# A vision block on one core: the bias products of the patch embedding move between its last two chunks, with ten warm-ups ahead and the weights' low parts on GpSimd

## The chip, the core and the metric

The kernel runs as one program on one core of a Trainium2 chip. The metric is the device time of one execution in microseconds (us). The engines that the text speaks of are TensorE (PE, matrix products), VectorE (DVE), ScalarE (ACT), GpSimd (POOL) and SyncE (SP, which here only issues transfers). They run at the same time, each in the order of its own instructions, and wait for each other by semaphores.

## The reference

512 tokens (32 images of 16 patches) of width 256 go through a patch embedding, one attention layer and one layer of 32 experts with a shared expert:

```python
h = einsum('bnp,dp->bnd', patches, W) + b          # 768 -> 256
h = h + attention(layernorm(h))                    # 16 heads of 64, causal, 16 tokens a sequence
h = h + experts(layernorm(h))                      # router, top 6 of 32, shared expert
```

The change is in the first line alone: patches (512 x 768) times W (768 x 256), plus the bias b, in float32.

## The kernel before, in words

Every float32 product is made of three: each operand is split into a high part (rounded to the type fp32r) and a low part (the rest), and hi\*hi, lo\*hi and hi\*lo are added in PSUM. ACT makes the high parts by a copy (`split_hi`, L895), DVE or POOL the low parts by a subtraction of the high part from the whole (`tt` at L1241 on DVE, `split_lo` at L1141 on POOL).

The embedding's 768 inputs come in KP = 6 chunks of 128. For each chunk SP issues one transfer of patches (`xp`, 256 KB) and one of weights (`w_tok`, 128 KB); ACT makes `xp_hi` and `wt_hi`; DVE makes `xp_lo` and `wt_lo`. These four tiles lie in memory that attention uses later, and the trace names them by that memory: **`xp_hi` appears as o_hi, `xp_lo` as o_lo, `wt_hi` as wu_hi, `wt_lo` as wu_lo**. PE multiplies them for NT = 4 tiles of 128 tokens, each in its own PSUM bank (named score_ps): 12 products of 256 columns a chunk (L492). Chunks 0 to 3 go chunk by chunk over all four tiles; the last two go tile by tile, so that tile 0 is done first.

Ahead of the chunks PE runs six warm-up products of zeros (`keep_warm`, L478), then eight bias products (a row of ones times `b_hi`, L486, and times `b_lo`, L489), which open the four sums, and one more warm-up.

Behind the embedding comes the first layer norm, tile by tile: DVE takes statistics of tile t (L1280, L1257), ACT the root (L915), DVE normalises to `xn` (L1265), PE transposes it (L515), ACT splits it (`xt_hi`, L895). ACT's order there is fixed by hand: the table load of the root (L908), high part of the first half of the value weights (`wv_hi`), root of tile 0, high part of the first half of the query weights (`wqk_hi`), root of tile 1, copy of `h` of tile 0 (L926), `xt_hi` of tile 0, and so on. POOL makes the low parts of the value, query and key weights in that order. Then PE runs the value products (L532), the query and key products (L555) and attention. Nothing in this kernel starts at a set time: after the first transfers every step is released by an earlier one.

SP's first transfers are the bias row `b_tok` (L378), the experts' bias `e_bias` spread over 128 partitions (L379), the twelve of the chunks, then those of the value, query and key weights in halves, constants and small rows.

Of the kernel before, what the change touches and what calls it, by code (L numbers as in the profile page):

```python
# [14 lines left out]
P = 128  # L15
F32 = mybir.dt.float32
F32R = mybir.dt.float32r
I32 = mybir.dt.int32
ALU = mybir.AluOpType
# [32 lines left out]
def vit_block(nc, xp_d, w_tok_d, b_tok_d, wq_d, wk_d, wv_d, wu_d, bu_d, router_d, ebias_d, experts_d,  # L52
# [28 lines left out]
    with ExitStack() as ctx:  # L81
# [3 lines left out]
        def sem(name):  # L85
            return ctx.enter_context(nc.semaphore(name))
# [158 lines left out]
        b_hi_ok = sem("b_hi_ok")  # L245
        b_lo_ok = sem("b_lo_ok")
        tok_hi_ok = sem("tok_hi_ok")
        tok_lo_ok = sem("tok_lo_ok")
        early_ok = sem("early_ok")
        early_mm = sem("early_mm")  # L250
        sel_ok = sem("sel_ok")
# [123 lines left out]

        @block.sync
        def _(sp):
            sp.dma_start(b_tok[:, :], b_tok_d).then_inc(bias_in, 16)  # L378
            sp.dma_start(e_bias[:, :], ebias_d.broadcast_to([P, E])).then_inc(ebias_in, 16)  # L379
            for c in range(KP):  # L380
                sp.dma_start(xp[:, c * T:(c + 1) * T], xp_d[c]).then_inc(patches_in[c], 16)
                sp.dma_start(w_tok[:, c, :], w_tok_d[c]).then_inc(w_tok_in[c], 16)

            def load_columns(i, w, half):
                cols = slice(half * BANK, (half + 1) * BANK)
                sp.dma_start(stage3[:, i, :, cols], w[:, :, cols].rearrange("k p n -> p k n")
                             ).then_inc(w_in[i][half], 16)
# [4 lines left out]
            load_columns(2, wk_d, 0)  # L392
            load_columns(0, wv_d, 1)
            sp.dma_start(bias_col[:, :], ebias_d.rearrange("o e -> e o")).then_inc(ebias_in, 16)
            load_columns(1, wq_d, 1)
            load_columns(2, wk_d, 1)
            sp.dma_start(b_u[:, :], bu_d.broadcast_to([P, D])).then_inc(small_in, 16)
# [3 lines left out]
                sp.wait_ge(w_lo_v[half], 1)  # L401
            sp.dma_start(wu_raw, wu_d.rearrange("g p n -> p g n")).then_inc(wu_in, 16)

            sp.wait_ge(tok_lo_ok, 2 * KP)

            def load_weights(e, b):
                sp.dma_start(raw[:, b, :], experts_d[bass.ds(e, 1)].rearrange("e p n -> (e p) n")
# [67 lines left out]
        def _(pe):  # L475
            def keep_warm(count, bank):
                for _ in range(count):
                    pe.matmul(banks[bank], warm[:, 0:P], warm[:, :], start=True, stop=True)  # L478

            pe.wait_ge(warm_ok, 1)  # L480
            keep_warm(6, 7)

            pe.wait_ge(b_hi_ok, 1)
            pe.wait_ge(one_ok, 2)
            for t in range(NT):
                pe.matmul(banks[t][:, 0:D], one_r[:, :], b_hi[:, :], start=True, stop=False)  # L486
            pe.wait_ge(b_lo_ok, 1)
            for t in range(NT):
                pe.matmul(banks[t][:, 0:D], one_r[:, :], b_lo[:, :], start=False, stop=False)  # L489
            keep_warm(1, 7)  # L490
            def patch_product(c, p, t):
                return pe.matmul(banks[t][:, 0:D], (xp_hi, xp_lo, xp_hi)[p][:, c, t * P:(t + 1) * P],  # L492
                                 (wt_hi, wt_hi, wt_lo)[p][:, c, :], start=False, stop=(c == KP - 1 and p == 2))

            for c in range(KP - 2):
                pe.wait_ge(tok_hi_ok, 2 * c + 2)
                for p in range(3):
                    if p == 1:
                        pe.wait_ge(tok_lo_ok, 2 * c + 1)
                    if p == 2:  # L500
                        pe.wait_ge(tok_lo_ok, 2 * c + 2)
                    for t in range(NT):
                        patch_product(c, p, t)
            for t in range(NT):
                for c in range(KP - 2, KP):
                    pe.wait_ge(tok_hi_ok, 2 * c + 2)
                    pe.wait_ge(tok_lo_ok, 2 * c + 2)
                    for p in range(3):
                        mm = patch_product(c, p, t)
                mm.then_inc(tok_mm, 1)  # L510

            def transpose_tile(nth, t, bank):
# [380 lines left out]
        def _(act):  # L893
            def split_hi(dst, src, done):
                nc.scalar.activation(dst, src, ACT.Copy).then_inc(done, 1)  # L895

            act.wait_ge(bias_in, 16)
            split_hi(b_hi[:, :], b_tok[:, :], b_hi_ok)
            act.wait_ge(one_ok, 1)
            split_hi(one_r[:, :], one_row[:, :], one_ok)  # L900
            for c in range(KP):
                act.wait_ge(patches_in[c], 16)
                split_hi(xp_hi[:, c, :], xp3[:, c, :], tok_hi_ok)
                act.wait_ge(w_tok_in[c], 16)
                split_hi(wt_hi[:, c, :], w_tok[:, c, :], tok_hi_ok)
# [231 lines left out]
        def _(pool):  # L1137
# [6 lines left out]
                ins = pool.memset(w[:, :, :].bitcast(F32), 0.0)  # L1144
            ins.then_inc(rt_zero, 1)
            pool.memset(before_b[:, P:T], 1.0).then_inc(before_ok, 1)

            def low_columns(i, half, dst, src, hi, done):
                pool.wait_ge(hi, half + 1)
# [76 lines left out]
        def _(dve):  # L1226
# [17 lines left out]
            dve.memset(one_row[:, :], 1.0).then_inc(one_ok, 1)  # L1244
            dve.memset(eps_col, LN_EPS).then_inc(eps_ok, 1)
            done(dve.memset(corr[:, :, E:], OUTDONE))
            dve.wait_ge(b_hi_ok, 1)
            tt(b_lo[:, :], b_tok[:, :], b_hi[:, :].bitcast(F32), ALU.subtract).then_inc(b_lo_ok, 1)
            for c in range(KP):
                dve.wait_ge(tok_hi_ok, 2 * c + 1)  # L1250
                tt(xp_lo[:, c, :], xp3[:, c, :], xp_hi[:, c, :].bitcast(F32), ALU.subtract).then_inc(tok_lo_ok, 1)
                dve.wait_ge(tok_hi_ok, 2 * c + 2)
                tt(wt_lo[:, c, :], w_tok[:, c, :], wt_hi[:, c, :].bitcast(F32), ALU.subtract).then_inc(tok_lo_ok, 1)

            def summary(nth, t):
                need(stat[nth, t])
# [369 lines left out]
```

## Time and profile before

| what | us |
|---|---|
| median of 3 runs | 147.87 (147.43 to 148.08) |
| the profiled execution: its time | 148.47 |
| the profiled execution: its span | 146.5 |

The span is from the first to the last instruction of the profile; 1.97 us of the profiled execution's time lie around it. All times inside the program below count from the span's start. A row of the timeline gives start, length, engine, line, operation, what it writes and reads, and how often it stands there in a row; in brackets the engine's idle time before it and who ended it. "PEld" is TensorE's weight load, "SPq" an issue of a transfer by SP.

### The profile page before, as it was taken

The page shows a single profiled execution, that of the slowest core. Times are in us where ns is not written, and L with a number is a line of the kernel's source. Part 1 is how long each engine was busy: PE and PEld are TensorE (multiplying, and loading weights), DVE is VectorE, ACT ScalarE, POOL GpSimd, SP SyncE. Part 2 cuts the span into 40 slices and gives each one's busy share as a digit, 9 for nine tenths or more (in the row PEclk, how much of TensorE's full clock was granted, in tenths as well). Part 3 has the DMA queues.
Part 4 walks back from the last instruction along what each step waited for, and adds up shares of the span by engine and source line. Part 5 has one row for each costly group of instructions (what it writes and reads, how often), then busy time and mean ns, then how long its engine had stood idle before and what let it go on. Part 6 is the DMA issues. An engine that isn't in the chain of part 4 may idle for free. (4 is left out here: it accounts for less than half of the span.)

```text
span 146.5 us, 2702 instructions
## 1 busy us (share of the span) xinstructions
PE 139.4 (95%) x918; PEld 108.0 (74%) x920; DVE 94.2 (64%) x235; ACT 76.0 (52%) x151; POOL 59.0 (40%) x63
## 2 busy tenths in 40 slices
PE   6999999789999999999989999999999999999991
PEld 2899876577877877877879996777745688858680
DVE  2384779945689599999995297178546753325520
ACT  5588589534344474565615616575625455431612
POOL 7001755682074466456460006833443905320200
PEclk9999999999999999999999999999999999999999
DMA  2999940049900000000898600240124270000003
GB/s 25 348 365 359 397 147 0 2 156 390 384 4 0 2 0 4 0 0 0 239 304 309 229 4 4 51 164 0 10 101 125 91 182 16 4 0 0 0 9 143
DMA packets 8962, 16.74 MB, mean 114 GB/s; under 512 B 1233, under 2 KB 3154, under 8 KB 8946
## 3 DMA queue, kind: packets, MB, share of 16 engines
q1 hardware_dynamic: 8946, 16.55, 33.6%
q8 instruction: 8, 0.13, 0.4%
q14 instruction: 8, 0.07, 0.2%
HBM read 15.96 MB, written 0.59 MB: 113 GB/s over the span
## 5 line engine op out<-in xcount | busy, mean ns | idle before, releaser
L1141 POOL TENSOR_TENSOR ex_lo<-xp,ex_hi 128x512 fp32r<-128x512 f32 (+1 forms) x16 | 17.5, 1107 | 24.0 <-ACT ex_hi L895 24.0
L1340 DVE SCALAR_TENSOR_TENSOR sc<-score_ps,consts 32x256 f32<-32x256 f32 x32 | 13.5, 421 | 7.2 <-PE score_ps L568 6.7
L1379 DVE STREAM_TRANSPOSE p_t<-pn 32x256 f32<-32x256 f32 x32 | 13.9, 434 | 0.4
L555 PE MATMUL bank<-xt_hi,wqk_hi 128*128 128x512 f32 x32 | 13.4, 420 | 0.0
L555 PE MATMUL bank<-xt_hi,wqk_lo 128*128 128x512 f32 x32 | 12.7, 398 | 0.0
L555 PE MATMUL bank<-xt_lo,wqk_hi 128*128 128x512 f32 x32 | 12.6, 394 | 0.0
L998 ACT ACTIVATE q_t<-bank 128x512 f32<-128x512 f32 x8 | 4.8, 598 | 14.2 <-PE bank L555 11.2
L1141 POOL TENSOR_TENSOR wqk_lo<-stage,wqk_hi 128x1024 fp32r<-128x1024 f32 x4 | 9.6, 2392 | 6.2 <-ACT wqk_hi L895 6.2
L1141 POOL TENSOR_TENSOR o_lo<-stage,o_hi 128x512 fp32r<-128x512 f32 x6 | 7.7, 1287 | 6.9 <-ACT o_hi L895 6.9
L895 ACT ACTIVATE ex_hi<-xp 128x512 fp32r<-128x512 f32 (+1 forms) x16 | 7.9, 517 | 3.9 <-PE bank L723 3.1
L568 PE MATMUL score_ps<-k_t,q_t 64*128 64x128 f32 x128 | 9.3, 285 | 0.0
L568 PEld LDWEIGHTS score_ps<-k_t,q_t 64*128 64x128 f32 x128 | 7.8, 187 | 2.0 <-issue 2.0
L895 ACT ACTIVATE hm_hi<-stage 128x512 fp32r<-128x512 f32 x8 | 5.1, 633 | 7.7 <-DVE stage L1241 7.6
L1178 POOL TENSOR_TENSOR pn<-pr,ri 128x256 f32<-128x256 f32 x7 | 4.3, 616 | 11.3 <-DVE ri L1370 11.3
L576 PE MATMUL bank<-p_t,v_sb 128*64 128x128 f32 x128 | 8.8, 279 | 0.1
L576 PEld LDWEIGHTS bank<-p_t,v_sb 128*64 128x64 f32 x128 | 6.8, 136 | 2.4 <-issue 1.8
L1241 DVE TENSOR_TENSOR hm_lo<-stage,hm_hi 128x512 fp32r<-128x512 f32 x8 | 6.8, 856 | 2.6 <-ACT hm_hi L895 2.6
L1141 POOL TENSOR_TENSOR wu_lo<-stage,wu_hi 128x256 fp32r<-128x256 f32 x8 | 6.6, 820 | 2.9 <-ACT wu_hi L895 2.9
L555 PEld LDWEIGHTS bank<-xt_hi,wqk_hi 128*128 128x128 f32 x32 | 6.0, 187 | 1.9
L555 PEld LDWEIGHTS bank<-xt_hi,wqk_lo 128*128 128x128 f32 x32 | 6.0, 188 | 1.4
L698 PE MATMUL score_ps<-xt_hi,ex_hi 128*128 128x512 f32 x16 | 6.9, 433 | 0.0
L1141 POOL TENSOR_TENSOR xt_lo<-stage,xt_hi 128x256 fp32r<-128x256 f32 x2 | 1.5, 731 | 13.6 <-ACT xt_hi L895 13.6
(238 smaller groups left out, 380.2 us busy)
## 6 DMA issues: line engine op xcount, KB each, us to landing
light_w<-expert_weights SPq DMA_DIRECT2D x10, 384.0 KB, 4.4
xp<-expert_weights SPq DMA_DIRECT2D x8, 384.0 KB, 4.4
xp<-patches_t SPq DMA_DIRECT2D x6, 256.0 KB, 4.1
stage<-w_v SPq DMA_DIRECT2D x2, 512.0 KB, 7.0
stage<-w_q SPq DMA_DIRECT2D x2, 512.0 KB, 7.9
stage<-w_k SPq DMA_DIRECT2D x2, 512.0 KB, 9.0
stage<-w_u SPq DMA_DIRECT2D x1, 1024.0 KB, 5.3
stage<-combine_rows SPq DMA_DIRECT2D x4, 256.0 KB, 3.2
```

The costliest lines, as they stand in the source:

```text
L555: mm = pe.matmul(banks[bank], ws, xs, start=(i == 0), stop=(i == 3 * KD - 1))
L568: mm = pe.matmul(score_ps[g % 2][:, (a * NT + t) * P:(a * NT + t + 1) * P], q_t[rows, g % 2, t * P:(t + 1) * P], k_t[rows, g % 2, t * P:(t ...
L576: mm = pe.matmul(banks[bank][HEAD * a:HEAD * (a + 1), t * P:(t + 1) * P], v_sb[:, t, (2 * g + a) * HEAD:(2 * g + a + 1) * HEAD], p_t[:, g ...
L698: mm = pe.matmul(bank, ws, xs, start=(i == 0), stop=(i == 3 * KD - 1))
L895: nc.scalar.activation(dst, src, ACT.Copy).then_inc(done, 1)
L998: nc.scalar.activation(q_t[:, g % 2, :], banks[6], ACT.Copy).then_inc(q_ok, 1)
L1141: pool.tensor_tensor(dst, src, hi.bitcast(F32), ALU.subtract).then_inc(done, 1)
L1178: pool.tensor_tensor(pn[:, :, :], pr[:, g % 2], ri[:, :].unsqueeze(2).broadcast_to([P, A8, BLOCK]), ALU.mult).then_inc(pn_ok, 1)
L1241: return dve.tensor_tensor(out, a, b, op)
L1340: ins = dve.scalar_tensor_tensor(out=sc[part, g % 2], in0=src[part, :, part], scalar=SCORE_SCALE, in1=mask8[part], op0=ALU.mult, op1=ALU.add)
L1379: ins = dve.transpose(p_t[rows, g % 2, :, rows], pn[rows, :])
```

## The change

Five things move, all ahead of the first layer norm:

- PE: ten warm-ups in place of six and one; the eight bias products leave the start, and stand in pairs between chunk 4 and chunk 5 of each token tile. The first patch product of each tile now opens its sum.
- POOL makes `wt_lo` of all six chunks; DVE keeps `xp_lo`. The one semaphore `tok_lo_ok` becomes two.
- SP: `b_tok` is issued behind the transfers of chunk 1, `e_bias` behind those of the value weights' second half and `bias_col`.
- ACT makes `b_hi` ahead of chunk 3, DVE makes `b_lo` ahead of chunk 4.

```diff
@@ sync
-            sp.dma_start(b_tok[:, :], b_tok_d).then_inc(bias_in, 16)
-            sp.dma_start(e_bias[:, :], ebias_d.broadcast_to([P, E])).then_inc(ebias_in, 16)
             for c in range(KP):
+                if c == 2:
+                    sp.dma_start(b_tok[:, :], b_tok_d).then_inc(bias_in, 16)
                 sp.dma_start(xp[:, c * T:(c + 1) * T], xp_d[c]).then_inc(patches_in[c], 16)
                 sp.dma_start(w_tok[:, c, :], w_tok_d[c]).then_inc(w_tok_in[c], 16)
...
             sp.dma_start(bias_col[:, :], ebias_d.rearrange("o e -> e o")).then_inc(ebias_in, 16)
+            sp.dma_start(e_bias[:, :], ebias_d.broadcast_to([P, E])).then_inc(ebias_in, 16)
             load_columns(1, wq_d, 1)
...
-            sp.wait_ge(tok_lo_ok, 2 * KP)
+            sp.wait_ge(xp_lo_ok, KP)
+            sp.wait_ge(wt_lo_ok, KP)
@@ tensor
-            keep_warm(6, 7)
-
-            pe.wait_ge(b_hi_ok, 1)
-            pe.wait_ge(one_ok, 2)
-            for t in range(NT):
-                pe.matmul(banks[t][:, 0:D], one_r[:, :], b_hi[:, :], start=True, stop=False)
-            pe.wait_ge(b_lo_ok, 1)
-            for t in range(NT):
-                pe.matmul(banks[t][:, 0:D], one_r[:, :], b_lo[:, :], start=False, stop=False)
-            keep_warm(1, 7)
+            keep_warm(10, 7)
...
-                                 (wt_hi, wt_hi, wt_lo)[p][:, c, :], start=False, stop=(c == KP - 1 and p == 2))
+                                 (wt_hi, wt_hi, wt_lo)[p][:, c, :], start=(c == 0 and p == 0),
+                                 stop=(c == KP - 1 and p == 2))
...
+            pe.wait_ge(b_hi_ok, 1)
+            pe.wait_ge(one_ok, 2)
+            pe.wait_ge(b_lo_ok, 1)
             for t in range(NT):
                 for c in range(KP - 2, KP):
                     pe.wait_ge(tok_hi_ok, 2 * c + 2)
-                    pe.wait_ge(tok_lo_ok, 2 * c + 2)
+                    pe.wait_ge(xp_lo_ok, c + 1)
+                    pe.wait_ge(wt_lo_ok, c + 1)
                     for p in range(3):
                         mm = patch_product(c, p, t)
+                    if c == KP - 2:
+                        for b_part in (b_hi, b_lo):
+                            pe.matmul(banks[t][:, 0:D], one_r[:, :], b_part[:, :], start=False, stop=False)
                 mm.then_inc(tok_mm, 1)
@@ scalar
-            act.wait_ge(bias_in, 16)
-            split_hi(b_hi[:, :], b_tok[:, :], b_hi_ok)
...
             for c in range(KP):
+                if c == KP // 2:
+                    act.wait_ge(bias_in, 16)
+                    split_hi(b_hi[:, :], b_tok[:, :], b_hi_ok)
@@ gpsimd
             pool.memset(before_b[:, P:T], 1.0).then_inc(before_ok, 1)
+            for c in range(KP):
+                pool.wait_ge(tok_hi_ok, 2 * c + 2)
+                split_lo(wt_lo[:, c, :], w_tok[:, c, :], wt_hi[:, c, :], wt_lo_ok)
@@ vector
-            dve.wait_ge(b_hi_ok, 1)
-            tt(b_lo[:, :], b_tok[:, :], b_hi[:, :].bitcast(F32), ALU.subtract).then_inc(b_lo_ok, 1)
             for c in range(KP):
+                if c == KP - 2:
+                    dve.wait_ge(b_hi_ok, 1)
+                    tt(b_lo[:, :], b_tok[:, :], b_hi[:, :].bitcast(F32), ALU.subtract).then_inc(b_lo_ok, 1)
                 dve.wait_ge(tok_hi_ok, 2 * c + 1)
                 tt(xp_lo[:, c, :], xp3[:, c, :], xp_hi[:, c, :].bitcast(F32), ALU.subtract).then_inc(xp_lo_ok, 1)
-                dve.wait_ge(tok_hi_ok, 2 * c + 2)
-                tt(wt_lo[:, c, :], w_tok[:, c, :], wt_hi[:, c, :].bitcast(F32), ALU.subtract).then_inc(tok_lo_ok, 1)
```

PE's order at the program's start, before (the names o_hi, o_lo, wu_hi, wu_lo are those of the four split tiles, as said above):

```order
L478 MATMUL bank<-warm 128x512 x6
L486 MATMUL score_ps<-b_hi,one_r 128x256 x4
L489 MATMUL score_ps<-b_lo,one_r 128x256 x4
L478 MATMUL bank<-warm 128x512
L492 MATMUL score_ps<-wu_hi,o_hi 128x256 x4
```

PE's order in the changed kernel, from its chunk 3 (the last that goes over all tiles) to the end of tile 0; ahead of it stand ten warm-ups and chunks 0 to 2 only:

```order
L487 MATMUL score_ps<-wu_hi,o_hi 128x256 x4
L487 MATMUL score_ps<-wu_hi,o_lo 128x256 x4
L487 MATMUL score_ps<-wu_lo,o_hi 128x256 x4
L487 MATMUL score_ps<-wu_hi,o_hi 128x256
L487 MATMUL score_ps<-wu_hi,o_lo 128x256
L487 MATMUL score_ps<-wu_lo,o_hi 128x256
L512 MATMUL score_ps<-b_hi,one_r 128x256
L512 MATMUL score_ps<-b_lo,one_r 128x256
L487 MATMUL score_ps<-wu_hi,o_hi 128x256
L487 MATMUL score_ps<-wu_hi,o_lo 128x256
L487 MATMUL score_ps<-wu_lo,o_hi 128x256
```

The two L512 rows are the pair of bias products, which each of the four tiles now has once, between its chunk 4 (three products) and its chunk 5 (three).

POOL's order around its first subtractions in the changed kernel, behind its memsets:

```order
L1150 MEMSET before_b 128x384
L1145 ISA
L1145 TENSOR_TENSOR wu_lo<-w_tok,wu_hi 128x256 [waits tok_hi_ok] x6
L1145 TENSOR_TENSOR wv_lo<-stage,wv_hi 128x2x512 [waits w_hi_v]
L1145 TENSOR_TENSOR wqk_lo<-stage,wqk_hi 128x2x512 [waits w_hi_q]
```

Before, the row of six is not there: the low part of the value weights (wv_lo) is POOL's first subtraction.

## Rows read from the trace of the kernel before

**Rows 1.** The page: busy time of the engines, share of the span.
```profile
PE 139.4 (95%) x918; PEld 108.0 (74%) x920; DVE 94.2 (64%) x235; ACT 76.0 (52%) x151; POOL 59.0 (40%) x63
```

**Rows 2.** The timeline: PE from its start to the end of tile 0.
```profile
1.18 2.74 PE L478 MATMUL bank<-warm 128*128 128x512 bf16 x6 [1.18 <-DVE warm L1243]
...
3.85 1.22 PE L486 MATMUL score_ps<-b_hi,one_r 1*128 1x256 f32 x4
...
6.16 1.22 PE L492 MATMUL score_ps<-wu_hi,o_hi 128*128 128x256 f32 x4
...
8.04 1.05 PE L492 MATMUL score_ps<-wu_lo,o_hi 128*128 128x256 f32 x4
...
8.89 1.05 PE L492 MATMUL score_ps<-wu_hi,o_hi 128*128 128x256 f32 x4
...
12.15 0.64 PE L492 MATMUL score_ps<-wu_hi,o_lo 128*128 128x256 f32 x4
...
12.62 0.64 PE L492 MATMUL score_ps<-wu_lo,o_hi 128*128 128x256 f32 x4
...
15.14 0.28 PE L492 MATMUL score_ps<-wu_lo,o_hi 128*128 128x256 f32 x1
```

**Rows 3.** The timeline: from the end of tile 0 to its split `xt_hi`.
```profile
13.17 1.04 ACT L895 ACTIVATE wv_hi<-stage 128x1024 fp32r<-128x1024 f32 x1
...
14.29 2.40 POOL L1141 TENSOR_TENSOR wv_lo<-stage,wv_hi 128x1024 fp32r<-128x1024 f32 x1 [10.90 <-ACT wv_hi L895]
...
15.46 0.43 DVE L1280 BATCH_NORM_STATS2 stats<-score_ps 128x6 f32<-128x256 f32 x1 [2.96 <-PE score_ps L492]
...
16.14 0.30 ACT L915 ACTIVATE std<-mv,eps_col 128x1 f32<-128x1 f32 x1 [1.93 <-DVE mv L1257]
...
16.35 1.04 ACT L895 ACTIVATE wqk_hi<-stage 128x1024 fp32r<-128x1024 f32 x1
...
18.07 0.38 ACT L895 ACTIVATE xt_hi<-bank 128x256 fp32r<-128x256 f32 x1
```

**Rows 4.** The timeline: the first transfers, and ACT's work on them.
```profile
0.72 0.36 SPq L378 DMA_DIRECT2D b_tok<-b_tok_row  x1
...
1.14 0.37 SPq L379 DMA_DIRECT2D e_bias<-expert_bias_row  x1
...
1.56 0.42 SPq L381 DMA_DIRECT2D xp<-patches_t  x1
...
2.23 0.42 ACT L895 ACTIVATE b_hi<-b_tok 1x256 fp32r<-1x256 f32 x1 [0.23 <-DMA b_tok<-b_tok_row]
...
5.17 0.63 ACT L895 ACTIVATE o_hi<-xp 128x512 fp32r<-128x512 f32 x1 [2.32 <-DMA xp<-patches_t]
...
11.76 1.28 ACT L908 ACT_TABLE_LOAD   x1
```

**Rows 5.** Windows: busy time by engine, PEclk the granted clock, DMA share, GB/s.
```profile
1.20:3.90 2.70, 2.70 (x7) 0.76 (x7) 0.49 (x4) 1.42 (x3) 2.18 (x4) 1.00 0.31 44
...
5.90:8.00 2.10, 2.10 (x10) 1.90 (x10) 2.03 (x5) 1.85 (x5) 0.00 (x0) 1.00 1.09 386
```

**Rows 6.** Groups and one tile: the subtractions, ns (POOL's: least, median, most).
```profile
L1241 DVE TENSOR_TENSOR o_lo<-xp,o_hi 128x512 fp32r<-128x512 f32 x6 | 4.2, 692 | 3.2 <-ACT o_hi L895 3.1
...
L1141 POOL TENSOR_TENSOR wu_lo<-stage,wu_hi x8: 724/824/919, 36.0 to 73.5; 128x256 fp32r<-128x256 f32 x8
```

**Rows 7.** The timeline: DVE beside a subtraction of POOL, later in the program.
```profile
21.60 2.40 POOL L1141 TENSOR_TENSOR wqk_lo<-stage,wqk_hi 128x1024 fp32r<-128x1024 f32 x1 [1.76 <-ACT wqk_hi L895]
...
23.10 0.95 DVE L1303 SCALAR_TENSOR_TENSOR tied<-e_bias,bias_col,consts 32x32 f32<-32x32 f32 x1
...
24.09 0.24 DVE L1306 SCALAR_TENSOR_TENSOR ahead<-e_bias,bias_col,tied 32x32 f32<-32x32 f32 x1
```

**Rows 8.** Landing of the query weights' first half, issued at 8.22 us.
```profile
DMA to landing us min/median/max: 7.0/7.0/7.0
```

**Rows 9.** DMA issues to 40 us: KB each, us to landing.
```profile
bias_col<-expert_bias_row SPq DMA_DIRECT2D x1, 0.1 KB, 8.2
```

More of the change, by code:

```diff
@@ L247, in vit_block @@
         tok_hi_ok = sem("tok_hi_ok")
-        tok_lo_ok = sem("tok_lo_ok")
+        xp_lo_ok = sem("xp_lo_ok")
+        wt_lo_ok = sem("wt_lo_ok")
         early_ok = sem("early_ok")
@@ L498, in _ @@
                     if p == 1:
-                        pe.wait_ge(tok_lo_ok, 2 * c + 1)
+                        pe.wait_ge(xp_lo_ok, c + 1)
                     if p == 2:
-                        pe.wait_ge(tok_lo_ok, 2 * c + 2)
+                        pe.wait_ge(wt_lo_ok, c + 1)
                     for t in range(NT):
                         patch_product(c, p, t)
+            pe.wait_ge(b_hi_ok, 1)
+            pe.wait_ge(one_ok, 2)
+            pe.wait_ge(b_lo_ok, 1)
             for t in range(NT):
@@ L506, in _ @@
                     pe.wait_ge(tok_hi_ok, 2 * c + 2)
-                    pe.wait_ge(tok_lo_ok, 2 * c + 2)
+                    pe.wait_ge(xp_lo_ok, c + 1)
+                    pe.wait_ge(wt_lo_ok, c + 1)
                     for p in range(3):
                         mm = patch_product(c, p, t)
+                    if c == KP - 2:
+                        for b_part in (b_hi, b_lo):
+                            pe.matmul(banks[t][:, 0:D], one_r[:, :], b_part[:, :], start=False, stop=False)
                 mm.then_inc(tok_mm, 1)
@@ L1246, in _ @@
             done(dve.memset(corr[:, :, E:], OUTDONE))
-            dve.wait_ge(b_hi_ok, 1)
-            tt(b_lo[:, :], b_tok[:, :], b_hi[:, :].bitcast(F32), ALU.subtract).then_inc(b_lo_ok, 1)
             for c in range(KP):
+                if c == KP - 2:
+                    dve.wait_ge(b_hi_ok, 1)
+                    tt(b_lo[:, :], b_tok[:, :], b_hi[:, :].bitcast(F32), ALU.subtract).then_inc(b_lo_ok, 1)
                 dve.wait_ge(tok_hi_ok, 2 * c + 1)
-                tt(xp_lo[:, c, :], xp3[:, c, :], xp_hi[:, c, :].bitcast(F32), ALU.subtract).then_inc(tok_lo_ok, 1)
-                dve.wait_ge(tok_hi_ok, 2 * c + 2)
-                tt(wt_lo[:, c, :], w_tok[:, c, :], wt_hi[:, c, :].bitcast(F32), ALU.subtract).then_inc(tok_lo_ok, 1)
+                tt(xp_lo[:, c, :], xp3[:, c, :], xp_hi[:, c, :].bitcast(F32), ALU.subtract).then_inc(xp_lo_ok, 1)
             def summary(nth, t):
```

## The prediction

> **What bounds the kernel now.** The page first: PE is busy for 95% of the span [rows 1], so the place of the change matters only if PE, or what PE waits for there, sets the time. The timeline of PE's start shows that it does, in two ways [rows 2]. PE never stands still from 1.18 us on, but its pace is not one: four patch products take 0.85 us (8.04 to 8.89), so 0.213 us for 256 columns, which is 1.2 GHz; four later ones take 0.47 us (12.15 to 12.62), 0.12 each, which is the 2.4 GHz level. Six warm-ups, eight bias products and a seventh warm-up fill 1.18 to 6.16, and the fast level is there only by 12.15 us, 6.0 us after the patch products began. The windows print a granted clock of 1.00 for the slow stretch too [rows 5]; here I trust the pace of the products.
>
> Then the way from tile 0 of the embedding into the layer norm [rows 3]. The last product of tile 0 starts at 15.14, DVE's statistics at 15.46 (they had waited 2.96 us for PE), ACT's root at 16.14 (idle 1.93 us, waiting for DVE), `wqk_hi` at 16.35, `xt_hi` of tile 0 at 18.07. ACT's order is fixed, so all of it hangs on the end of tile 0. The second input, `wv_lo`, is done at 14.29 + 2.40 = 16.69, ahead of `xt_hi`. Behind this point each step is released by an earlier one; I expect a shift here to reach the end of the span whole.
>
> Last the transfers [rows 4]. SP issues `b_tok` at 0.72, `e_bias` at 1.14 and the first patches at 1.56, which ACT begins on at 5.17 after 2.32 us of idling. From 1.20 to 3.90 the queue moved 44 GB/s, from 5.90 to 8.00 386 GB/s [rows 5]: the 128 small pieces of `e_bias` stand first in the queue, and little else moves.
>
> **The change, part by part.**
>
> *SP.* The first patches are issued 0.84 us earlier (1.56 to 0.72), the chunks from 2 on 0.42 us, since `b_tok` stands ahead of chunk 2. How much earlier they land no row shows. At least by the issue: ACT starts at 5.17 - 0.84 = 4.33. At most as fast as `b_tok`, used 1.51 us after its issue (0.72 to 2.23), plus 256 KB at 386 GB/s, 0.68 us: 2.9. I take 3.6, between them, as the small pieces are gone from the head of the queue. For the query weights' first half, issued at 8.22 and landed 7.0 later, at 15.2 [rows 8], the shift lies between 0.42 and the 1.57 of the first chunk (5.17 to 3.6): 13.65 to 14.8. I take 14.2.
>
> *ACT.* A chunk takes (11.76 - 5.17) / 6 = 1.10 us; from 3.6, with 0.42 for `b_hi`, the last is done near 10.6. `wv_hi` starts 1.41 behind that, as before (11.76 to 13.17), so it ends near 13, and POOL's `wv_lo` 2.4 later, at 15.4, if POOL is free by 13. Moving `b_hi` costs nothing that counts: DVE and POOL are the slower pair, as follows.
>
> *DVE and POOL.* A subtraction of 128x512 takes DVE 0.69; one of 128x256 takes POOL 0.72 to 0.92 [rows 6]. Side by side they would keep up with ACT's 1.10. But they do not run side by side everywhere: POOL's `wqk_lo` runs from 21.60 to 24.00, and DVE's small `tied`, begun at 23.10, ends at 24.05, after 0.95 us; its twin `ahead` takes 0.24 with POOL idle [rows 7]. The Trainium skill (SBUF — State Buffer, Who interferes with whom) says that a DVE instruction with two SBUF inputs and a GpSimd instruction that reads SBUF exclude each other for the whole instruction; the trace agrees with those 0.95 us. Taken strictly for `xp_lo` and `wt_lo`, 0.69 + 0.73 a chunk, that rule puts the last `wt_lo` at 13.05 and the gain at 1.8; the sum below goes by rows. Per chunk I count between 1.10 (no exclusion, ACT's pace) and 0.69 + 0.92 = 1.61 (strictly one after the other, POOL at its slowest). `tied` ended 0.05 after POOL and not 0.24, so a waiting instruction has its start behind it: 0.69 + 0.73 - 0.12 = 1.3 is what I take. First `wt_lo`: 3.6 + 0.63 (ACT) + 0.69 + 0.73 = 5.65; five more by 1.3, and 0.3 for `b_lo`: the last is done at 12.45 (bounds 11.4, that is ACT's 10.6 and one subtraction, and 14.0).
>
> *PE.* Ten warm-ups of 512 columns at 1.2 GHz, 0.427 each (six took 2.74 with the last one's tail), last from 1.18 to 5.45; by 3.6 + 1.1 the first chunk is ready, so PE has no gap and begins on patches at 5.45 instead of 6.16. From then on it is either fast at once: chunks 0 to 3, 48 products by 0.12, are done at 11.2; or fast from 8.0: twelve slow products, 36 fast ones, 12.3. Tile 0 now holds eight products instead of six: the pair of bias products adds 0.24 a tile, 0.96 in all, at 0.12 each (they have the same 256 columns), in place of the 1.7 us or so at the slow level ahead. Tile 0's chunk 5 waits for the last `wt_lo`, 12.45. Then pick-up 0.05, two products 0.24, and 0.32 from the last product's start to the statistics: 13.06. With a rise at 8.0 it is 12.3 + 0.84 + 0.32 = 13.46. Tiles 1 to 3 follow by 0.96, the last near 16, when `xt_hi` of tile 0 starts; ACT's order asks for the roots of tiles 2 and 3 only behind that.
>
> *The sum.* Statistics at 13.06 instead of 15.46, 2.4 earlier; `wqk_hi`, 0.89 behind them, could start at 13.95, but its transfer lands at 14.2: 2.15 earlier than 16.35. `xt_hi` of tile 0 then starts at 15.9, with `wv_lo` done at 15.4. So 2.15 us of span: 146.5 to 144.35, and the profiled execution's 148.47 to 146.3. The median of before lies 0.6 below its profiled execution. That gap can be the profile's own cost, and then the new median is 145.7; or it is the place of the clock's rise, which moves tile 0 in the old kernel and, by the sum, hardly in the new one, and then it stays near 146.3. I take 146.0.
>
> What the edits cost if the cover is gone: `e_bias` is needed by `tied` near 21. `bias_col`, issued next to its new place at 9.91, took 8.2 [rows 9], landed at 18.1; 2.9 us of slack, then one for one. The new waits on PE hold only patch products. SP's two waits come long after both are met.
>
> **The rivals.**
>
> *The clock does not rise earlier.* Warm-ups of zeros filled 2.7 us before [rows 2] and no rise followed them at once; if only the patch products bring it, it comes 6.0 us after 5.45, at 11.45. By then 28 products are done, the other 20 take 2.4: 13.85, and statistics at 13.85 + 0.84 + 0.32 = 15.0. Gain 0.5; time 148.0 by the profile, 147.4 at the median. For it: nothing in the trace shows a warm-up to count. Against: they stopped at 3.85, and one-row bias products came behind.
>
> *The transfers hardly land earlier.* By the issue alone: `wqk_hi` at 14.8, gain 1.55: 146.9 by the profile, 146.6 between the two readings.
>
> *Less exclusion and quick transfers.* Tile 0's statistics at 12.36 with a fast PE from 5.45, `wqk_hi` at 13.65: gain 2.7 to 3.0, time 145.2 to 145.5.
>
> *Slower: POOL becomes the bound.* All four tiles wait for the last `wt_lo`, and `wv_lo` stands behind it on POOL. Statistics are as late as before when that `wt_lo` ends at 14.85, so at (14.85 - 0.3 - 5.65) / 5 = 1.78 us a chunk; from 1.93 the loss passes 0.74 us. At 2.2 a chunk it ends at 16.95, statistics at 17.56, and the kernel is 2.1 us slower: 150.0 at the median. For it speaks only that no row shows six such pairs in a row; the slowest POOL row, 0.92, with DVE's 0.69 stays at 1.61.
>
> **How the numbers follow.** 0.5% of the median, 0.74 us, is about what a measurement of this kernel can tell from no change: faster is below 147.13, slower above 148.61. The forecast (145.5 to 146.5) gets 0.55, the late transfers 0.13 (146.5 to 147.1, faster for the most part), the quick case 0.11, the unmoved clock 0.14 (147.0 to 147.9, same for the most part), the slower case 0.07. Faster: 0.55 + 0.11 + 0.10 + 0.03 = 0.79; slower 0.06, just short of its case; same 0.15. The range from 145.1 to 147.3 holds the forecast, the late transfers, most of the quick case and a part of the unmoved clock.
>
> **What would show it.** Products of 256 columns 0.12 apart before 8.5 us; ACT's first `xp_hi` between 2.9 and 4.3; POOL's six `wt_lo` and DVE's `xp_lo` ending in turns, some 1.3 apart, and not both within 0.7; a wait of PE for the last `wt_lo` in tile 0; `wqk_hi` released by its transfer at 13.7 to 14.8; `tied` earlier by the same shift as `xt_hi`. I am wrong if the slow pace lasts beyond 9 us, if the last `wt_lo` ends after 14, or if a shift at `xt_hi` is used up further on.

## The result, and the profile after

| kernel | median, us | runs | profiled execution | its span |
|---|---|---|---|---|
| before | 147.88 (147.33 to 148.57) | 20 | 148.47 | 146.5 |
| changed | 148.35 (147.85 to 150.61) | 20 | 147.85 | 146.0 |

The changed kernel takes 1.0042 times as long as the one before, with a 95% interval of 1.0024 to 1.006: a loss of about 0.47 us, where 1.9 us of gain were forecast. Medians and ranges are of all executions; the ratios, here and below, leave out the few in a slower state (two of the changed kernel's 20). The two profiled executions say the opposite of the medians (the changed one is 0.62 us faster). Both facts are right: the profiled execution of before is slower than 16 of the 20 of its kernel, the one of the changed kernel is the fastest of its 20. The experiments below go into why the executions differ.

The page of the changed kernel, which answers to [rows 1]: PE is as busy as before, POOL has six more instructions and DVE six fewer.

```profile
PE 139.0 (95%) x923; PEld 106.2 (73%) x923; DVE 93.1 (64%) x229; ACT 75.8 (52%) x151; POOL 65.0 (45%) x69
```

The timeline of the changed kernel, several engines, which answers to [rows 2 to 4] and [rows 7]. L481 are warm-ups, L487 patch products, L512 the bias products, L518 the transposes of the layer norm, "PEld" the weight loads.

```profile
3.43 0.63 ACT L898 ACTIVATE o_hi<-xp 128x512 fp32r<-128x512 f32 x1 [1.11 <-DMA xp<-patches_t]
...
5.06 1.28 PE L487 MATMUL score_ps<-wu_hi,o_hi 128*128 128x256 f32 x4
6.18 0.64 PE L487 MATMUL score_ps<-wu_hi,o_lo 128*128 128x256 f32 x4
6.66 0.64 PE L487 MATMUL score_ps<-wu_lo,o_hi 128*128 128x256 f32 x4
...
11.08 1.17 POOL L1145 TENSOR_TENSOR wu_lo<-w_tok,wu_hi 128x256 fp32r<-128x256 f32 x1
...
12.70 0.28 PE L487 MATMUL score_ps<-wu_lo,o_hi 128*128 128x256 f32 x1
...
13.02 0.43 DVE L1286 BATCH_NORM_STATS2 stats<-score_ps 128x6 f32<-128x256 f32 x1 [1.36 <-PE score_ps L487]
13.06 0.28 PE L487 MATMUL score_ps<-wu_lo,o_hi 128*128 128x256 f32 x1
13.27 0.18 PEld L512 LDWEIGHTS score_ps<-b_hi,one_r 1*128 1x128 f32 x1
13.27 0.38 PE L512 MATMUL score_ps<-b_hi,one_r 1*128 1x256 f32 x1
13.38 0.18 PEld L512 LDWEIGHTS score_ps<-b_lo,one_r 1*128 1x128 f32 x1
...
13.49 0.27 PE L512 MATMUL score_ps<-b_lo,one_r 1*128 1x256 f32 x1
13.69 0.19 PEld L487 LDWEIGHTS score_ps<-wu_hi,o_hi 128*128 128x128 f32 x1
13.70 0.39 PE L487 MATMUL score_ps<-wu_hi,o_hi 128*128 128x256 f32 x1
...
13.92 0.28 PE L487 MATMUL score_ps<-wu_hi,o_lo 128*128 128x256 f32 x1
...
14.04 0.28 PE L487 MATMUL score_ps<-wu_lo,o_hi 128*128 128x256 f32 x1
...
14.78 1.06 ACT L898 ACTIVATE wqk_hi<-stage 128x1024 fp32r<-128x1024 f32 x1 [0.78 <-DMA stage<-w_q]
...
16.72 0.28 PE L487 MATMUL score_ps<-wu_lo,o_hi 128*128 128x256 f32 x1
...
17.06 0.38 PE L518 MATMUL bank<-consts,xn 128*128 128x128 f32 x2
...
17.48 0.39 ACT L898 ACTIVATE xt_hi<-bank 128x256 fp32r<-128x256 f32 x1 [1.19 <-PE bank L518]
...
22.52 0.95 DVE L1309 SCALAR_TENSOR_TENSOR tied<-e_bias,bias_col,consts 32x32 f32<-32x32 f32 x1
```

Read it from the top. The first chunk comes 1.74 us earlier (5.17 to 3.43), PE starts on patches at 5.06 and is at the 0.12 pace by 6.2. Tile 0's last product starts at 12.70 instead of 15.14 and its statistics at 13.02 instead of 15.46. So far the gain is there. Then it is spent. Around each pair of bias products the products start 0.21, 0.22, 0.21 and 0.22 apart (13.06, 13.27, 13.49, 13.70, 13.92) and not 0.12. Tile 1's last product starts at 14.04, 1.34 behind tile 0's, and tile 3's at 16.72. Only then, since PE takes its instructions in order, does it transpose tile 0 (17.06). ACT, done with everything else, stands 1.19 us for that, and `xt_hi` starts at 17.48 instead of 18.07. From there the shift of 0.59 is kept: `tied` moves from 23.10 to 22.52.

POOL's subtractions of the patch weights in the changed kernel, as a group (ns: least, median, most; then first and last start in us), which answers to [rows 6]:

```profile
L1145 POOL TENSOR_TENSOR wu_lo<-w_tok,wu_hi x6: 922/1038/1171, 4.4 to 11.1; 128x256 fp32r<-128x256 f32 x6
```

Beside DVE's `xp_lo` the same operation takes 0.92 to 1.17 us on POOL, where [rows 6] had 0.72 to 0.92. And the landing of the query weights' first half in the changed kernel, issued at 7.65, which answers to [rows 8]:

```profile
DMA to landing us min/median/max: 7.1/7.1/7.1
```

It lands 0.5 us earlier than before, about as much as its issue is earlier (0.57), and no more.

### The profile page after: what moved, and what is told of

The parts are those of the page before. It is cut to its first block and busy times, and to the rows that moved or that the text cites. A ratio compares the mean times of both kernels' runs of the same rounds, so it can differ in the third digit from the quotient of the medians.

```text
span 146.0 us, 2712 instructions
## 1 busy us (share of the span) xinstructions
PE 139.0 (95%) x923; PEld 106.2 (73%) x923; DVE 93.1 (64%) x229; ACT 75.8 (52%) x151; POOL 65.0 (45%) x69
## 2 busy tenths in 40 slices
DMA packets 8962, 16.74 MB, mean 115 GB/s; under 512 B 1233, under 2 KB 3154, under 8 KB 8946
## 5 line engine op out<-in xcount | busy, mean ns | idle before, releaser
L1002 ACT ACTIVATE q_t<-bank 128x512 f32<-128x512 f32 x8 | 4.8, 598 | 14.2 <-PE bank L558 11.2
L1248 DVE TENSOR_TENSOR o_lo<-xp,o_hi 128x512 fp32r<-128x512 f32 x6 | 4.6, 770 | 5.0 <-ACT o_hi L898 5.0
L1145 POOL TENSOR_TENSOR wu_lo<-w_tok,wu_hi 128x256 fp32r<-128x256 f32 x6 | 6.1, 1030 | 2.7 <-ACT wu_hi L898 2.5
```

The costliest lines, as they stand in the source:

```text
L1002: nc.scalar.activation(q_t[:, g % 2, :], banks[6], ACT.Copy).then_inc(q_ok, 1)
L1145: pool.tensor_tensor(dst, src, hi.bitcast(F32), ALU.subtract).then_inc(done, 1)
L1248: return dve.tensor_tensor(out, a, b, op)
```

## The experiments

Three theories were open. **The pairs:** one-row bias products between products over 128 rows cost PE 0.62 us a pair and not 0.24, and that eats the gain. **The exclusion:** DVE and POOL hinder each other, the last `wt_lo` is late, and that eats it. **The basis:** the place of the clock's rise differs between executions of the old kernel, so its profiled execution was no measure of its median.

The twelve runs in one table. "Rise" is the start of the first patch product that the next one follows after 0.12 us or little more, and not after 0.21; in p_after1, e1, e3, e4, e6 and e7 that is already the second patch product, so that the level may have risen earlier. "Last `wt_lo`" is its end; "last product" the start of tile 3's last patch product; these and `xt_hi` of tile 0 are from the profiled execution, whose own time stands last. The ratios are against the kernel before in the same session: its median was 147.88 us beside the changed kernel's first row, 147.58 beside e1 to e4, 147.75 beside p_before and e5 to e7, and 147.80 beside the others, so medians of different sessions are compared by their ratios.

| run | median | ratio (95%) | rise | last `wt_lo` | last product | `xt_hi` | profiled |
|---|---|---|---|---|---|---|---|
| before, first profile | | | 11.9 | 12.50 | 17.30 | 18.07 | 148.47 |
| p_before | | | 10.1 | 12.50 | 16.68 | 17.45 | 147.73 |
| changed, first profile | 148.35 | 1.0042 | 6.1 | 12.25 | 16.72 | 17.48 | 147.85 |
| p_after1 | | | 5.3 | 13.13 | 17.59 | 18.36 | 148.71 |
| p_after2 | | | 5.9 | 12.59 | 17.06 | 17.83 | 148.56 |
| e1_no_bias | 147.38 | 0.9988 (0.9961 to 1.0016) | 4.9 | 12.86 | 15.47 | 16.48 | 147.01 |
| e2_together | 147.26 | 0.9983 (0.9958 to 1.0007) | 6.5 | 12.89 | 15.75 | 16.51 | 146.81 |
| e3_rows128 | 147.43 | 0.999 (0.9964 to 1.0016) | 5.3 | 12.66 | 15.97 | 16.74 | 147.21 |
| e4_dve_low | 148.24 | 1.0024 (0.9997 to 1.0051) | 5.4 | 12.57 | 17.08 | 17.85 | 148.22 |
| e5_sp_only | 147.19 | 0.9952 (0.9928 to 0.9975) | 8.6 | 12.16 | 15.79 | 16.86 | 147.37 |
| e6_rows128_start | 146.95 | 0.996 (0.9938 to 0.9982) | 6.7 | 12.46 | 15.12 | 16.18 | 146.68 |
| e7_combo | 147.16 | 0.9959 (0.9937 to 0.998) | 5.6 | 12.37 | 14.99 | 16.26 | 146.86 |
| e8_last_chunk | 146.76 | 0.9925 (0.9898 to 0.9952) | 6.9 | 12.73 | 14.95 | 16.54 | 147.14 |
| e9_six_warm | 149.11 | 1.0091 (1.0058 to 1.0124) | 9.7 | 12.68 | 17.91 | 18.67 | 149.14 |

In every row the profiled time less `xt_hi` is 130.3 to 130.7 us. So nothing behind this point gives back or takes away more than 0.4 us, and all kernels can be compared at `xt_hi`.

### The pairs: e1, e2, e3

e1_no_bias, the changed kernel without its eight bias products; the embedding then lacks its bias.

```diff
-                    if c == KP - 2:
-                        for b_part in (b_hi, b_lo):
-                            pe.matmul(banks[t][:, 0:D], one_r[:, :], b_part[:, :], start=False, stop=False)
```

> The changed kernel with the eight bias products left out (the embedding's bias is missing from the output; its splits and waits stay). Theory S (switching between one-row and 128-row products is what the bias pairs cost): a tile takes 0.72 us instead of 1.34, the last patch product ends near 14.8 instead of 16.84, xt_hi of tile 0 starts near 16.3, held by the query weights' transfer; 1.2 us less than the changed kernel's 148.35, near 147.1. Rival C (only the place of the clock's rise matters, and the pairs cost their columns, 0.24 a tile): 0.5 us less at most.

e2_together, the same eight products in one stretch ahead of the tile-by-tile part:

```diff
             for t in range(NT):
+                for b_part in (b_hi, b_lo):
+                    pe.matmul(banks[t][:, 0:D], one_r[:, :], b_part[:, :], start=False, stop=False)
+            for t in range(NT):
                 for c in range(KP - 2, KP):
...
-                    if c == KP - 2:
-                        for b_part in (b_hi, b_lo):
-                            pe.matmul(banks[t][:, 0:D], one_r[:, :], b_part[:, :], start=False, stop=False)
```

> The changed kernel with its eight bias products in one stretch between chunk 3 and the last two chunks. Theory S: two switches instead of eight; the eight products take 1.2 to 1.4 us instead of 4 x 0.62, the patches end near 15.8, 1.0 us less than the changed kernel in all, near 147.4. Rival C (the columns are the price): no difference from the changed kernel, 148.35.

e3_rows128, the pairs where the change puts them, but over 128 rows, of which 127 are zeros (the high parts and the row of ones are written into row 0 as before):

```diff
-        b_hi = sb("b_hi", [1, D], F32R)
-        b_lo = sb("b_lo", [1, D], F32R)
+        b_hi = sb("b_hi", [P, D], F32R)
+        b_lo = sb("b_lo", [P, D], F32R)
-        one_r = sb("one_r", [1, P], F32R)
+        one_r = sb("one_r", [P, P], F32R)
...
+            for x in (one_r, b_hi, b_lo):
+                dve.memset(x[:, :].bitcast(F32), 0.0).then_inc(b_zero, 1)
...
```

> The changed kernel with bias products over 128 rows (zeros below row 0, same columns, same places). Theory S: products follow each other by 0.12 without a step, a tile takes 0.96, patches end near 15.3; 1.2 us less than the changed kernel, near 147.1. Rival L (the extra weight loads and waits cost it, not the number of rows): still 1.34 a tile, 148.35.

The timeline of e3 around tile 1's pair, PE and its weight loads (its patch products are L488, its bias products L513):

```profile
13.47 0.28 PE L488 MATMUL score_ps<-wu_lo,o_hi 128*128 128x256 f32 x1
13.48 0.19 PEld L513 LDWEIGHTS score_ps<-b_hi,one_r 128*128 128x128 f32 x1
13.59 0.28 PE L513 MATMUL score_ps<-b_hi,one_r 128*128 128x256 f32 x1
...
13.71 0.28 PE L513 MATMUL score_ps<-b_lo,one_r 128*128 128x256 f32 x1
...
13.83 0.28 PE L488 MATMUL score_ps<-wu_hi,o_hi 128*128 128x256 f32 x1
```

The timeline of e2 around its stretch of bias products, PE:

```profile
11.75 0.38 PE L505 MATMUL score_ps<-b_hi,one_r 1*128 1x256 f32 x1
11.97 0.28 PE L505 MATMUL score_ps<-b_lo,one_r 1*128 1x256 f32 x1
12.09 0.27 PE L505 MATMUL score_ps<-b_hi,one_r 1*128 1x256 f32 x1
...
12.68 0.27 PE L505 MATMUL score_ps<-b_lo,one_r 1*128 1x256 f32 x1
12.89 0.39 PE L487 MATMUL score_ps<-wu_hi,o_hi 128*128 128x256 f32 x1
13.11 0.28 PE L487 MATMUL score_ps<-wu_hi,o_lo 128*128 128x256 f32 x1
```

Over 128 rows the products go 0.12 apart through the pair, and each weight load starts one product ahead of its use (13.48 for 13.59). In the changed kernel the first load behind a change of kind starts with its product, in both directions (13.27 and 13.27; 13.69 and 13.70), while the load of the second one-row product is ahead again (13.38 for 13.49). In e2 the one-row products are 0.12 apart among themselves, and the steps of 0.21 and 0.22 stand only where the kind changes, two at each change (the chunk ahead of 11.75 ends with a step of 0.21 too). So the price belongs to the change of kind. A pair has two changes, four long steps of 0.86 us together in place of 0.48; by the tiles (1.34 apart in the changed kernel, 0.95 in e3 with its 0.24 a pair, 0.72 in e1 with none) it is 0.62, 0.38 more than I took. The Trainium skill (TensorEngine Tiling (Array Packing), Key Properties) says that changing the tiling mode drains TensorE; the steps at each change of row count would fit that, but that the engine's mode changes with the row count is not seen in a trace.

Measured against the last `wt_lo`, the last product comes 4.47 us behind it in the changed kernel, 4.46 and 4.47 in its two other profiles and 4.51 in e4; 3.31 in e3, 2.86 in e2 and 2.61 in e1. The step from 4.47 to 3.31 is three pairs of 0.38 and 0.02. By the ratios, e1 to e3 are 0.8 to 0.9 us faster than the changed kernel, though only level with the kernel before: so the pairs turned a small gain or a draw into a loss, and they alone don't account for the whole gain that I forecast. In e1 the next limit shows: `wqk_hi` waits for its transfer to 15.06, and `xt_hi` starts 1.42 behind that. Besides, the profiled executions of e1 to e3 are 0.2 to 0.5 us faster than their medians; what the other executions lose is not traced.

### The exclusion: e4

e4_dve_low, the changed kernel with `wt_lo` back on DVE:

```diff
-            for c in range(KP):
-                pool.wait_ge(tok_hi_ok, 2 * c + 2)
-                split_lo(wt_lo[:, c, :], w_tok[:, c, :], wt_hi[:, c, :], wt_lo_ok)
...
                 tt(xp_lo[:, c, :], xp3[:, c, :], xp_hi[:, c, :].bitcast(F32), ALU.subtract).then_inc(xp_lo_ok, 1)
+                dve.wait_ge(tok_hi_ok, 2 * c + 2)
+                tt(wt_lo[:, c, :], w_tok[:, c, :], wt_hi[:, c, :].bitcast(F32), ALU.subtract).then_inc(wt_lo_ok, 1)
```

> The changed kernel with wt_lo back on VectorE. Theory S: the last wt_lo comes near 11.5 instead of 12.25, which only tile 0's chunk 5 waited for (0.05 us): no change beyond 0.2 us, 148.35. Rival P (VectorE and GpSimd excluding each other is the price): about 1 us less.

The effect is there: from the end of the last `wt_hi` to that of the last `wt_lo` it is 1.30, 1.52 and 1.08 us on POOL (the three profiles of the changed kernel) and 0.75 on DVE (11.82 to 12.57 in e4, 11.75 to 12.50 before). So `wt_lo` on POOL is done 0.3 to 0.8 us later after its input is ready. But in e4 that input came later (11.82, against 10.95 in the changed kernel's first profile and 11.61 and 11.51 in the other two), `xt_hi` started at 17.85, and its ratio of 1.0024 (0.9997 to 1.0051) can't be told from the changed kernel's 1.0042 (1.0024 to 1.006). The gain of about 1 us that the theory of the exclusion asked for is not there; what smaller part of the total time the exclusion costs is not settled.

### The basis, and the parts that help: p_before, e5, e6, e7

p_before is the kernel before once more, for a second profile.

> The kernel before once more, unchanged, for another look at where its clock rises. Theory C2 (the place of the rise differs from execution to execution and its profile of before was a late one): the rise comes earlier than 11.95 us, and the time lies as far below 148.47 as the patches end earlier: for a rise at 9 us the patches end near 16.0, the time is near 147.3. Rival F (the rise is tied to the work): 11.95 again, 148.4.

The timeline of p_before, PE:

```profile
6.49 1.22 PE L492 MATMUL score_ps<-wu_hi,o_hi 128*128 128x256 f32 x4
...
9.21 1.04 PE L492 MATMUL score_ps<-wu_hi,o_hi 128*128 128x256 f32 x4
10.07 0.67 PE L492 MATMUL score_ps<-wu_hi,o_lo 128*128 128x256 f32 x4
...
14.52 0.28 PE L492 MATMUL score_ps<-wu_lo,o_hi 128*128 128x256 f32 x1
...
16.68 0.28 PE L492 MATMUL score_ps<-wu_lo,o_hi 128*128 128x256 f32 x1
```

The fast level comes at 10.1 and not at 11.9, tile 0's last product starts at 14.52 and not at 15.14 [rows 2], tile 3's at 16.68 and not at 17.30, and the time is 147.73, at the median of that session (147.75). The last `wt_lo` ends at 12.50 in both profiles, so the 0.62 us at `xt_hi` come from the place of the rise, and they are most of the 0.74 us between the two times. As far as two profiles can show it, the late rise was the gap of 0.6 us between profile and median of before.

e5_sp_only, the kernel before with the one edit that `e_bias` is issued behind `bias_col`:

```diff
-            sp.dma_start(e_bias[:, :], ebias_d.broadcast_to([P, E])).then_inc(ebias_in, 16)
...
             sp.dma_start(bias_col[:, :], ebias_d.rearrange("o e -> e o")).then_inc(ebias_in, 16)
+            sp.dma_start(e_bias[:, :], ebias_d.broadcast_to([P, E])).then_inc(ebias_in, 16)
```

> The kernel before with e_bias issued behind bias_col, and nothing else of the change. Theory T (the patches and the query weights land a little earlier, 0.4 to 0.8 us, but the slow clock sets the time): patch products begin near 5.5 to 6.0, 0.2 to 0.4 us less than before. Rival U (the transfers set the time): 0.8 us or more less.

e6_rows128_start, the kernel before with its bias products, at the start as they were, over 128 rows (the edit of e3):

```diff
-        b_hi = sb("b_hi", [1, D], F32R)
-        b_lo = sb("b_lo", [1, D], F32R)
+        b_hi = sb("b_hi", [P, D], F32R)
+        b_lo = sb("b_lo", [P, D], F32R)
...
-        one_r = sb("one_r", [1, P], F32R)
+        one_r = sb("one_r", [P, P], F32R)
...
```

> The kernel before with its bias products, in their place at the start, over 128 rows (zeros below row 0). Theory W (one-row products do not bring the clock up, 128-row ones do): the rise comes between 4 and 7.5 us as with ten warm-ups, the patches end near 15.0, 12.5 for the last wt_lo and 2.5 more, and the time is 0.4 to 0.8 us below before. Rival N (the number of rows does not matter to the clock): rise between 8.5 and 12, time as before.

The timeline of e6, PE (bias products L487 and L490, patch products L493):

```profile
3.80 1.19 PE L487 MATMUL score_ps<-b_hi,one_r 128*128 128x256 f32 x4
4.79 1.05 PE L490 MATMUL score_ps<-b_lo,one_r 128*128 128x256 f32 x4
...
6.50 0.74 PE L493 MATMUL score_ps<-wu_hi,o_hi 128*128 128x256 f32 x4 [0.22 <-ACT wu_hi L896]
7.08 0.64 PE L493 MATMUL score_ps<-wu_hi,o_lo 128*128 128x256 f32 x4
```

The same eight products at the same place, and the patch products are fast from the first chunk on, where p_before had sixteen at steps of 0.21 us. e7_combo has both edits, those of e5 and of e6:

```diff
-        b_hi = sb("b_hi", [1, D], F32R)
+        b_hi = sb("b_hi", [P, D], F32R)
...
-            sp.dma_start(e_bias[:, :], ebias_d.broadcast_to([P, E])).then_inc(ebias_in, 16)
...
             sp.dma_start(bias_col[:, :], ebias_d.rearrange("o e -> e o")).then_inc(ebias_in, 16)
+            sp.dma_start(e_bias[:, :], ebias_d.broadcast_to([P, E])).then_inc(ebias_in, 16)
...
```

> The last two together: before, with e_bias issued behind bias_col and 128-row bias products at the start; wt_lo stays on VectorE. Theory W: rise between 4 and 7.5 us, no bias pairs among the patches, last patch product 2.5 us behind the last wt_lo (near 12.3), so near 14.9; then the query weights' transfer, landing near 15, holds wqk_hi: near 0.8 to 1.0 us below before. Rival N: as the run with e_bias alone.

Each edit alone gains 0.4 to 0.5%, both together no more. The timeline of e7, ACT, shows why:

```profile
14.85 1.06 ACT L896 ACTIVATE wqk_hi<-stage 128x1024 fp32r<-128x1024 f32 x1 [0.46 <-DMA stage<-w_q]
...
15.99 0.36 ACT L929 ACTIVATE h<-score_ps 128x256 f32<-128x256 f32 x1
16.26 0.37 ACT L896 ACTIVATE xt_hi<-bank 128x256 fp32r<-128x256 f32 x1
```

PE's last patch product starts at 14.99, and now ACT waits 0.46 us for the query weights and reaches `xt_hi` with no idle time left. ACT waits for the same transfer in e5 (0.52) and e6 (0.42), and goes on to `xt_hi` without a stop. So each edit alone already reaches that transfer, a floor which the faster start doesn't pass.

### The changed kernel again, and two versions: p_after1, p_after2, e8, e9

p_after1 and p_after2 are the changed kernel, for two more profiles.

> The changed kernel once more, unchanged. Theory D (the last wt_lo sets the end of the patches, 4.47 us behind it, and the clock's rise does not, while it comes before 8 us): last wt_lo between 12.2 and 13.0, last patch product 4.4 to 4.5 us behind it, time between 147.8 and 148.7 as it falls. Rival C (the rise sets it): the end follows the rise, 0.44 us for each us.

> The changed kernel a third time, as above: theory D the last patch product 4.4 to 4.5 us behind the last wt_lo, rival C the end follows the rise.

The timeline of p_after1, PE at the head of its tile-by-tile part:

```profile
10.62 0.70 PE L487 MATMUL score_ps<-wu_lo,o_hi 128*128 128x256 f32 x4
12.14 0.35 PE L487 MATMUL score_ps<-wu_hi,o_hi 128*128 128x256 f32 x1 [0.82 <-POOL wu_lo L1145]
```

Here PE is fast from 5.3 on, outruns the subtractions and stands 0.82 us for POOL. Over the three profiles `xt_hi` starts 5.23, 5.23 and 5.24 us behind the end of the last `wt_lo` (12.25, 13.13, 12.59): with the clock up early, these three executions of the changed kernel are as long as their last `wt_lo` is late, and the first profile had the earliest.

e8_last_chunk is e7 with only the last chunk tile by tile, and with the transfer of the constants behind that of the first half of the query weights:

```diff
-            sp.dma_start(consts[:, :], consts_d).then_inc(const_in, 16)
             load_columns(1, wq_d, 0)
+            sp.dma_start(consts[:, :], consts_d).then_inc(const_in, 16)
...
-            for c in range(KP - 2):
+            for c in range(KP - 1):
...
-                for c in range(KP - 2, KP):
+                for c in range(KP - 1, KP):
```

> The run with e_bias late and 128-row bias products at the start, and two steps more: only the last chunk goes tile by tile, and the constants are issued behind the first half of the query weights. Theory D: the patches end 1.4 us behind the last wt_lo, near 13.9, the query weights land near 14.0 instead of 14.8, xt_hi of tile 0 starts near 15.5 instead of 16.26: 0.7 us below that run, near 146.4. Rival K (the constants, needed by the transposes, now land last): no gain, or a loss of some tenths.

The timeline of e8, ACT:

```profile
14.88 0.30 ACT L918 ACTIVATE std<-mv,eps_col 128x1 f32<-128x1 f32 x1 [0.43 <-DVE mv L1263]
15.08 1.04 ACT L896 ACTIVATE wqk_hi<-stage 128x1024 fp32r<-128x1024 f32 x1
...
16.54 0.38 ACT L896 ACTIVATE xt_hi<-bank 128x256 fp32r<-128x256 f32 x1
```

The wait for the query weights is gone, and ACT waits for tile 0's statistics in its place, since PE takes chunk 4 over all four tiles first. It has the lowest median and ratio of the study: 146.76 us, 0.75% below the kernel before and by the ratios 1.7 us below the changed one, though 0.4 us short of what I expected of it. Its interval overlaps those of e5 to e7, and its profiled execution reaches `xt_hi` 0.28 us later than that of e7, so what its two edits add to e7 is not shown.

e9_six_warm is the changed kernel with six warm-ups:

```diff
-            keep_warm(10, 7)
+            keep_warm(6, 7)
```

> The changed kernel with six warm-ups instead of ten. Theory D: the first chunk's high parts are ready near 4.4, PE idles some 0.6 us and starts there; the rise stays below 8 us, the last wt_lo sets the end as before: 148.3, as the changed kernel. Rival C (ten are needed for the clock): rise later by some us, near 148.8.

The timeline of e9, PE:

```profile
4.57 1.23 PE L487 MATMUL score_ps<-wu_hi,o_hi 128*128 128x256 f32 x4 [0.66 <-ACT wu_hi L898]
...
9.01 0.95 PE L487 MATMUL score_ps<-wu_lo,o_hi 128*128 128x256 f32 x4
9.79 0.64 PE L487 MATMUL score_ps<-wu_hi,o_hi 128*128 128x256 f32 x4
```

PE stands still for 0.66 us ahead of the patches, the slow pace lasts to 9.7, and the kernel is 0.9% slower than before. That four warm-ups less would change nothing was wrong: with ten the fast level is there by 5.3 to 6.1, within the first chunk. Whether the missing warm-ups or the gap that they leave delays it, this run does not separate.

## Why the prediction was wrong

It forecast 146.0 us and a gain; it was 148.35 and a small loss, outside the range. Its steps in order:

- **The transfers, first chunk:** `xp_hi` at 3.6, measured 3.43 (3.26 and 3.43 in the other two profiles). Close, and within its bounds.
- **The clock:** fast by 8.0 at the latest, measured 5.3 to 6.1 in three profiles. Right, and the rival of an unmoved clock is out.
- **The subtractions:** last `wt_lo` at 12.45 with bounds 11.4 and 14.0, measured 12.25, 12.59 and 13.13. Right, and the rows fit the exclusion of the step: POOL's six took 1.04, 0.94 and 0.98 us in the middle (0.73 for the one that hardly met a subtraction of DVE, at 7.97 in p_after1), and `b_lo` on DVE took 0.95 us (0.41 in e4, where POOL subtracts nothing). Taken strictly the rule of the Trainium skill (SBUF — State Buffer, Who interferes with whom) gave 13.05, within what the three profiles show.
- **Tile 0's statistics:** 13.06, measured 13.02. Right in this profile; 13.37 and 13.90 in the two others, as the last `wt_lo` was later there.
- **ACT and `wv_lo`:** done at 15.4, measured 16.26 (13.88 + 2.38), as `wv_hi` waited for its own transfer. It bound nothing here: `xt_hi` came at 17.48.
- **The query weights:** `wqk_hi` at 14.2, measured 14.78, at the end of the step's bounds (14.8), and in p_after2 15.55, outside them. The first chunk gained 1.74 us from the queue, this transfer only its earlier issue. In the first profile this alone would have put `xt_hi` at 17.48 - 1.19 = 16.29.
- **"The pair of bias products adds 0.24 a tile": the first step that failed.** It adds 0.62 (tiles 1.34 apart, e1's without the pair 0.72). The 0.12 was the price of products of one kind in a row; none of the rows of before that I had read showed a change of kind at the fast level inside a chain. Three pairs stand behind the last `wt_lo`: 3 x 0.38 = 1.14 us.
- **"All of it hangs on the end of tile 0", with tiles 1 to 3 only following: the second.** `xt_hi` of tile 0 reads a transpose that PE issues behind the products of all four tiles and one warm-up; from the start of tile 3's last product it takes 0.76 us. So the end of tile 3 sets it. The prediction's own numbers say so once PE's order is counted: tile 0's last product at 12.74, tile 3's 3 x 0.96 later at 15.62, `xt_hi` at 16.38 and not at 15.9. With the pair at 0.24 the changed kernel's last product would have started at 16.72 - 1.14 = 15.58 and `xt_hi` at 16.34, 0.44 behind the 15.9 that I took.

The trace of before held the second step already (PE and ACT):

```profile
17.30 0.28 PE L492 MATMUL score_ps<-wu_lo,o_hi 128*128 128x256 f32 x1
...
17.58 0.36 ACT L926 ACTIVATE h<-score_ps 128x256 f32<-128x256 f32 x1
17.65 0.38 PE L515 MATMUL bank<-consts,xn 128*128 128x128 f32 x2
```

Where ACT waits for nothing, `xt_hi` starts 0.27 behind this copy of `h` (15.99 and 16.26 in e7). Here ACT could have started it at 17.85, and it started at 18.07, 0.42 behind the transposes, as in the changed kernel (17.06 and 17.48). So PE's end of tile 3 was the later of the two ways by 0.2 us, and the row shows no bracket of idle time for it.

- **Profile against median: the third, smaller.** I put half of the gap of 0.6 us down to a cost of profiling. By p_before it was the late rise, which the changed kernel doesn't have: 0.3 us.
- **A shift at `xt_hi` is kept to the end.** Right: 0.59 there, 0.58 at `tied`, 0.5 in the span; and 130.3 to 130.7 us behind it in all fourteen profiles above.

The sum with these terms: 146.0 + 0.3 (basis) + 0.44 (end of tile 3) + 1.14 (pairs) = 147.9, the profiled execution's 147.85. The other half us to the median fits a last `wt_lo` that is later than 12.25, as in the two other profiles (12.59 and 13.13); that most executions are like those two is inferred, not traced.

The slower rival that I gave, POOL as the bound at over 1.78 us a chunk, isn't what happened: POOL's longest subtraction of the eighteen took 1.34 us. The loss came through a price on PE that I had no rival for, and none of the three signs of being wrong that I named came up: the slow pace ended by 6.1, the last `wt_lo` ended before 14, and the shift at `xt_hi` was kept.

What is open: what the move of `wt_lo` to POOL costs in total (e4 didn't settle it); why the medians of e1 to e3 are only level with the kernel before, though their profiled executions reach `xt_hi` 0.7 to 1.0 us earlier than p_before; and how many rows a bias product must have to be spared the step, as only 1 and 128 were tried.

## What to carry to other kernels

A one-row product is cheap among its like and dear as a guest among full-height ones: keep such products together, or fill their operands with zero rows, which cost PE no time here (e3, e6). When an in-order engine makes a tile's last input, what counts is the end of all that stands ahead of it in its order, not the end of that tile; a wait of 0.2 us can stand in a trace without a bracket, so compare start with start before you say which of two close ways is the longer. And one profile of a kernel with a clock that rises during its start is one draw: second profiles of the same kernel put `xt_hi` 0.62 us (before) and 0.88 us (changed) elsewhere, more than the 0.47 us that the change made at the median.

## What the runs showed of the hardware that I had not expected

- At 2.4 GHz a change between one-row and 128-row products costs two steps of 0.21 to 0.22 us in place of 0.12 (e2: two changes; the changed kernel: eight), and the first weight load behind a change isn't started ahead (13.27 with its product at 13.27), where the others are (13.38 for 13.49).
- With eight one-row products between the warm-ups and the patches the fast level came at 8.6, 10.1 and 11.9 us, 2.7 to 5.7 us after the patch products began. With the same eight products over 128 rows at the same place it was there within those products in e7 (the last four take 0.12 each from 4.9 on) and within the first chunk in e6 and e8 (6.7 and 6.9).
- The place of the rise differs by 1.8 us between two executions of one kernel on the same data (before, 10.1 and 11.9); `xt_hi` lay 0.62 us apart in them, and the times 0.74.
- With `b_tok` and the 128 small pieces of `e_bias` out of the head of the queue the first chunk came 1.74 us earlier, of which 0.84 is its earlier issue (in e5, with `e_bias` alone moved, 1.34 earlier, of which 0.42 is issue); the last chunk (the row of ACT's table load behind it, 11.76 before) came 0.8 us earlier in one profile and 0.1 to 0.3 in the others.
